# First steps of every engine in an order of their own, and split transposing transfers

**Profiler page.** The page is one execution under the profiler, slowest core; times in us unless marked ns, Lnnn a source line. Parts: engine busy times, 40 slices in busy tenths (PEclk is TensorE's granted clock), DMA queues, the critical chain, the costliest instruction groups (busy, mean ns, idle before and its releaser), DMA issues. The chain is left out here.

```text
span 1038.5 us, 26004 instructions
## 1 busy us (share of the span) xinstructions
PE 986.2 (95%) x8192; PEld 823.5 (79%) x8192; DVE 758.0 (73%) x1932; ACT 709.9 (68%) x1609; POOL 764.8 (74%) x1102
## 2 busy tenths in 40 slices
PE   0579999999999999999999999999999999999998
PEld 0347888888888888888888888888888888888887
DVE  4677778778777777877877777787787677777553
ACT  2567777776767677677676767767767677777654
POOL 4656777777777777777777777777777687776655
PEclk9989999999999999999999999999999999999999
DMA  5233344444344344334443434433443343443322
GB/s 179 58 72 71 74 97 86 79 92 88 82 87 102 73 91 95 87 79 91 91 80 86 102 75 90 94 87 81 89 93 78 86 95 75 91 100 67 78 62 62
DMA packets 229031, 89.46 MB, mean 86 GB/s; under 512 B 206112, under 2 KB 224032, under 8 KB 228896
## 3 DMA queue, kind: packets, MB, share of 16 engines
q1 hardware_dynamic: 222752, 71.01, 33.5%
q0 software_dynamic: 6144, 16.79, 5.3%
HBM read 20.65 MB, written 16.78 MB: 36 GB/s over the span
## 5 line engine op out<-in xcount | busy, mean ns | idle before, releaser
L447 POOL TENSOR_TENSOR hid_l<-hid,hid_h 128x512 f16<-128x512 f32 x192 | 222.5, 1160 | 14.5 <-ACT hid_h L616 12.4
L890 DVE SCALAR_TENSOR_TENSOR hid<-ps_u,sg 128x512 f32<-128x512 f32 x192 | 131.1, 683 | 114.2 <-POOL hid_l L447 94.6
L1068 PE MATMUL ps_g<-y_t,gate_w 128*128 128x256 f16 x1536 | 199.4, 273 | 0.3 <-ACT sg L610 0.3
L1068 PE MATMUL ps_u<-y_t,up_w 128*128 128x256 f16 x1536 | 199.1, 273 | 0.0
L1099 PE MATMUL ps_d<-down_w,hid_h 128*128 128x256 f16 x768 | 178.0, 273 | 1.5 <-POOL hid_l L447 1.5
L1099 PE MATMUL ps_d<-down_w,hid_l 128*128 128x256 f16 x768 | 178.0, 273 | 0.0
L1068 PEld LDWEIGHTS ps_g<-y_t,gate_w 128*128 128x128 f16 x1536 | 150.4, 98 | 30.3 <-issue 0.5
L1068 PEld LDWEIGHTS ps_u<-y_t,up_w 128*128 128x128 f16 x1536 | 150.3, 98 | 17.1
L366 POOL DMA_INDIRECT raw<-table,idx_all x128 | 135.4, 1058 | 27.5 <-issue 15.3
L555 ACT ACTIVATE sq_junk<-ps_k 128x256 f32<-128x256 f32 x128 | 48.7, 381 | 125.0 <-PE ps_k L995 125.0
L992 PE MATMUL ps_k<-wqkv_h,x_t 128*128 128x512 f16 x256 | 98.5, 385 | 34.7 <-DMA x_t<-x_hl 34.4
(11 more groups left out here) (95 smaller groups left out, 2271.2 us busy)
## 6 DMA issues: line engine op xcount, KB each, us to landing
out<-result SPq DMA_DIRECT2D x64, 256.0 KB
raw<-table,idx_all POOLq DMA_INDIRECT x128, 3.2
x_t<-x_hl SPq DMA_TRANSPOSE x64
o_t<-o_hl SPq DMA_TRANSPOSE x64, 3.9
y_t<-y_hl SPq DMA_TRANSPOSE x64, 3.1
wqkv_f<-w_qkv SPq DMA_DIRECT2D x1, 768.0 KB, 4.3
gate_i<-w_gate SPq DMA_DIRECT2D x1, 768.0 KB, 7.5
up_i<-w_up SPq DMA_DIRECT2D x1, 768.0 KB, 9.0
```

Of the source, the lines that this page charges most:

```text
L447: pool.tensor_tensor(hid_l[:, 2 * p:2 * p + 2, :], hid[:, p, :, :], hid_h[:, 2 * p:2 * p + 2, :], ALU.subtract).then_inc(hl_done, 1)
L890: dve.scalar_tensor_tensor(hid[:, p, :, :], ps_u[:, :, :], 0.5 / INT8, sg[:, n % 2, :, :], ALU.mult, ALU.mult).then_inc(hid_done, 1)
L1068: last = pe.matmul(dst[:, j, :], w[:, c, cols], y[:, half, c, :, :].rearrange("p t d -> p (t d)"), start=(half == 0 and j == 0 and c == 0) ...
```

**Starting point.**

| what | value |
| --- | --- |
| time, median of 3 runs | 1039.67 us (1038.92 to 1041.72) |
| profiled execution, its own time | 1040.81 us |
| its span in the profile | 1038.5 us |
| TensorE busy (matmul) | 986.2 us, 95% |
| VectorE, ScalarE, GpSimd busy | 758.0, 709.9, 764.8 us |
| granted TensorE clock, first five of 40 slices | 0.9, 0.9, 0.8, 0.9, 0.9 of full |
| o_t transfer, issue to landing, median of 64 | 3.9 us |
| y_t transfer, issue to landing, median of 64 | 3.1 us |

**Computes.**

```python
h = take(fake_quantize(weight), x)              # rows on a block-scaled e4m3-like grid
n = layernorm(h)
q, k, v = split(n @ W_qkv); q, k = rmsnorm(q), rmsnorm(k)
q, k = relu(q), relu(k)                         # per head of 16
kv = k^T v; out = (q @ kv) / (q @ sum(k) + 1e-6)
h = h + out @ W_out + b_out
m = layernorm(h)
h = h + (silu(m @ (w_gate/127)^T) * (m @ (w_up/127)^T)) @ (w_down/127)^T
```

**Change tried.** Every engine gets a function `opening()` that calls the stages of its first 12 to 15 steps in a list written out by hand; the loop over `step(s)` then starts at a later s, in the order of before within a step. On ScalarE, the first calls were `high_weights`, the output weights and the gate weights, and VectorE had `masks` and `low_weights` in its steps 0 and 8; now they stand at other places of the lists. The transposing transfers of x, o and y become two each, with a semaphore of their own for either half; what writes a half waits for the transfer of that half alone, and TensorE waits for both. The diff, cut to its core (the same for o and y as for x, the lists only by their beginnings):

```diff
-            def turn_x(g):
+            def turn_x_high(g):
                 sp.wait_ge(xh_done, g + 1)
+                if g >= 2:
+                    sp.wait_ge(kvp_done, TILES * (g - 1))
+                    sp.wait_ge(q_done, g - 1)
+                sp.dma_start_transpose(x_t[:, g % 2, 0:4, :],
+                                       x_hl[:, g % 2, 0, :, :, :].rearrange("p c t d -> p (c t d)")
+                                       ).then_inc(xh_turned[g % 2], 16)
+
+            def turn_x_low(g):
                 sp.wait_ge(xl_done, g + 1)
                 if g >= 2:
                     sp.wait_ge(kvp_done, TILES * (g - 1))
                     sp.wait_ge(q_done, g - 1)
-                sp.dma_start_transpose(x_t[:, g % 2, :, :],
-                                       x_hl[:, g % 2, :, :, :, :].rearrange("p s c t d -> p (s c t d)")
-                                       ).then_inc(x_turned[g % 2], 16)
+                sp.dma_start_transpose(x_t[:, g % 2, 4:8, :],
+                                       x_hl[:, g % 2, 1, :, :, :].rearrange("p c t d -> p (c t d)")
+                                       ).then_inc(xl_turned[g % 2], 16)
...
+            def opening():                       # SyncE
+                turn_x_high(0)
+                turn_x_low(0)
+                turn_x_high(1)
+                turn_x_low(1)
+                turn_o_high(0)
+                turn_o_low(0)
...
-            for s in range(NG + 8):
+            opening()
+            for s in range(12, NG + 8):
...
+            def opening():                       # GpSimd
+                gather(0, 1)
+                gather(0, 0)
+                gather(1, 1)
+                gather(1, 0)
+                block_scale(0)
+                gather(2, 0)
+                gather(2, 1)
+                sign_weights()
+                block_scale(1)
+                variance_1(0)
+                rstd_1(0)
+                offset_1(0)
+                block_scale(2)
+                gather(3, 1)
+                x_low(0)
...
+            def opening():                       # ScalarE
+                magic_number(0)
+                magic_number(1)
+                norm_1(0)
+                x_high(0)
+                bias_to_psum()
+                high_weights()
+                magic_number(2)
+                gate_weights()
+                norm_1(1)
+                key_square(0, 0)
...
+            def opening():                       # VectorE
+                block_max(0)
+                block_inverse(0)
+                scale_rows(0)
+                shift_rows(0)
+                block_max(1)
+                grid_rows(0)
+                row_values(0)
+                stats_1(0)
+                moments_1(0)
+                minus_mean_1(0)
...
+                scale_rows(2)
+                minus_mean_1(1)
+                low_weights()
...
+            def opening():                       # TensorE
+                project_kv(0, 0)
+                project_kv(0, 1)
+                project_q(0)
+                kv_product(0, 0)
+                kv_product(0, 1)
+                query_sums(0)
+                attend(0, 0)
+                attend(0, 1)
+                project_kv(1, 0)
...
-            for s in range(NG + 6):
+            opening()
+            for s in range(12, NG + 6):
...
-                pe.wait_ge(x_turned[g % 2], landed(g))
+                pe.wait_ge(xh_turned[g % 2], landed(g))
+                pe.wait_ge(xl_turned[g % 2], landed(g))
```

More of the change, by code:

```diff
@@ L322, in step @@
                 if live(g):
-                    turn_x(g)
+                    turn_x_high(g)
+                    turn_x_low(g)
                 g = s - 8
@@ L448, in hidden_low @@
                                    ALU.subtract).then_inc(hl_done, 1)
+            def opening():
[14 more added lines that the diff above has]
+                x_low(0)
+                variance_1(1)
+                rstd_1(1)
+                gather(3, 0)
+                offset_1(1)
+                gather(4, 0)
+                gather(4, 1)
+                key_variance(0)
+                key_rstd(0)
+                variance_1(2)
+                x_low(1)
+                block_scale(3)
+                query_eps(0)
+                block_scale(4)
+                rstd_1(2)
+                offset_1(2)
+                key_variance(1)
+                key_rstd(1)
+                x_low(2)
+                variance_1(3)
+                rstd_1(3)
+                gather(5, 0)
+                offset_1(3)
+                query_eps(1)
+                gather(6, 0)
+                gather(5, 1)
+                x_low(3)
+                variance_2(0)
+                key_variance(2)
+                key_rstd(2)
+                gather(6, 1)
+                variance_1(4)
+                rstd_2(0)
+                block_scale(5)
+                offset_2(0)
+                rstd_1(4)
+                y_low(0)
+                offset_1(4)
+                query_eps(2)
+                x_low(4)
+                variance_2(1)
+                rstd_2(1)
+                key_variance(3)
+                gather(7, 1)
+                block_scale(6)
+                key_rstd(3)
+                variance_1(5)
+                query_eps(3)
+                rstd_1(5)
+                offset_1(5)
+                offset_2(1)
+                gather(7, 0)
+                gather(8, 1)
+                y_low(1)
+                key_variance(4)
+                x_low(5)
+                block_scale(7)
+                key_rstd(4)
+                hidden_low(0, 0)
+                gather(8, 0)
+                variance_2(2)
+                variance_1(6)
+                rstd_2(2)
+                query_eps(4)
+                rstd_1(6)
+                offset_1(6)
+                gather(9, 0)
+                offset_2(2)
+                hidden_low(0, 1)
+                gather(9, 1)
+                x_low(6)
+                key_variance(5)
+                block_scale(8)
+                key_rstd(5)
+                hidden_low(0, 2)
+                y_low(2)
+                hidden_low(1, 0)
+                variance_1(7)
+                gather(10, 1)
+                variance_2(3)
+                rstd_1(7)
+                rstd_2(3)
+                offset_2(3)
+                offset_1(7)
+                query_eps(5)
+                hidden_low(1, 1)
+                key_variance(6)
+                variance_2(4)
+                y_low(3)
+                hidden_low(1, 2)
+                key_rstd(6)
+                rstd_2(4)
+                block_scale(9)
+                offset_2(4)
+                x_low(7)
+                query_eps(6)
+                variance_1(8)
+                gather(10, 0)
+                rstd_1(8)
+                gather(11, 1)
+                offset_1(8)
+                hidden_low(2, 0)
+                key_variance(7)
+                y_low(4)
+                block_scale(10)
+                hidden_low(2, 1)
+                key_rstd(7)
+                variance_1(9)
+                variance_2(5)
+                rstd_2(5)
+                hidden_low(2, 2)
+                rstd_1(9)
+                offset_2(5)
+                offset_1(9)
+                gather(11, 0)
+                x_low(8)
+                query_eps(7)
+                hidden_low(3, 0)
+                hidden_low(3, 1)
+                gather(12, 1)
+                gather(12, 0)
+                y_low(5)
+                key_variance(8)
+                hidden_low(3, 2)
+                key_rstd(8)
+                x_low(9)
+                block_scale(11)
+                variance_2(6)
+                rstd_2(6)
+                hidden_low(4, 0)
+                variance_1(10)
+                rstd_1(10)
+                offset_1(10)
+                offset_2(6)
+                block_scale(12)
+                query_eps(8)
+                gather(13, 1)
+                key_variance(9)
+                hidden_low(4, 1)
+                key_rstd(9)
+                x_low(10)
+                y_low(6)
+                hidden_low(4, 2)
+                variance_2(7)
+                rstd_2(7)
+                query_eps(9)
+                variance_1(11)
+                offset_2(7)
+                rstd_1(11)
+                hidden_low(5, 0)
+                y_low(7)
+                gather(13, 0)
+                offset_1(11)
+                key_variance(10)
+                hidden_low(5, 1)
+                gather(14, 1)
+                gather(14, 0)
+                variance_2(8)
+                key_rstd(10)
+                hidden_low(5, 2)
+                x_low(11)
+                block_scale(13)
+                rstd_2(8)
+                offset_2(8)
+                hidden_low(6, 0)
@@ L495, in step @@
                     hidden_low(g, 0)
-            for s in range(NG + 9):
+            opening()
+            for s in range(15, NG + 9):
                 step(s)
```

(352 more changed lines are left out.)

475 lines of the change are left out of this document (397 added, 78 removed).

**Predicted.** The prediction took TensorE to bound the kernel. About 9 us from the earlier first matmul and perhaps 3 us of shorter later waits, together 12 us, gave 1028 us, between 1018 and 1041.

**After the run.** Change in run time: -0.94%.

| | before | after |
| --- | --- | --- |
| median of the runs (four each) | 1039.34 us (1038.92 to 1041.72) | 1030.42 us (1028.07 to 1031.50) |
| profiled execution, its own time | 1040.81 us | 1028.07 us |
| its span in the profile | 1038.5 us | 1026.3 us |
| TensorE busy | 986.2 us | 985.4 us |

The ratio of after to before is 0.9906, with a 95% interval of 0.9883 to 0.993: 8.9 us less by the medians. The two spans differ by 12.2 us. In a second measurement of the same two kernels the medians were 1039.28 and 1028.50 us, 10.8 us less (see the fifth experiment).

What follows compares the result with a forecast made beforehand.

Steps and rivals of the forecast that it cites:

- main step: In the opening, conversions moved behind the first normalisation bring the first matmul from 34.4 to 25 to 26 us, about 9 us.
- That TensorE bounds the kernel and the repeated part is not touched: TensorE is busy from about 93 us; groups of 15.2 us keep their order, so any gain comes from the first 93 us.
- First matmul at 25 to 26 us, for 9 us: In the opening, the chain ending near 21.4 us plus 4.1 us of transfer starts TensorE earlier, worth about 9 us.
- The chain from the block maximum to the last transfer of x: In the opening, the same 13.4 us as before, started from about 8 us, ends near 21.4 us.
- Another 3 us, as shorter waits, from the interleaving and the earlier high halves: Behind the first matmul, in the first 93 us, perhaps 3 of 12.6 us of TensorE's later waits are won.
- The doubled transfers fit into the slack of 2 us that o_t had in the repeated part: In the repeated part, the second transfer of o costs at most 1.2 us of issue, inside 2 us of spare time.
- The rival that made the time 1059 us: Repeated part: halves cost nearly a whole each, one behind the other; o_t 2.5 us later, 31 us in all; slower 0.16.
- The forecast of 1028 us: Time of the whole kernel after the change, between 1018 and 1041 us; faster 0.77, same 0.07, slower 0.16.
- The predicted 12: Total gain in the first 93 us: about 9 us by the earlier first matmul and perhaps 3 us of later waits.

Runs made afterwards that it cites:

- the fifth experiment: The changed kernel itself, with nothing further altered, measured again beside the kernel before on another chip than the first four experiments: 1028.50 us, ratio 0.9897.

**Why the prediction was right in its main step, and where it missed.**

The main cause of the 8.9 us is the earlier first matmul. It moved from 34.4 to 24.6 us, and the repeated part, at 15.25 us for a group before and after, hands this on to the end. Moving the weight conversions and masks behind the first normalisation, with nothing else changed, took the kernel from 1039.6 to 1030.3 us. Putting them back in front in the changed kernel started the first matmul 7.0 us later and made the profiled span 7.2 us longer. All the rest of the change, the split included, adds little to that: in two measurements the changed kernel was 8.9 and 10.8 us below the kernel before, the moved conversions alone 9.3 us.

- **That TensorE bounds the kernel and the repeated part is not touched:** right. One instruction of the repeated part stands 12.0 us earlier, of 12.2 us between the spans.
- **First matmul at 25 to 26 us, for 9 us:** right, at 24.6 us, for 9.8. Inside it three things missed. The chain from the block maximum to the last transfer of x took 14.1 us (7.66 to 21.72), not 13.4: GpSimd had a gather of 1.1 us ahead of the low half of x, which began 1.65 us behind the high half, where it had been 0.08 us. The first half of x_t landed in 3.1 us, where the whole had taken 4.1. And x_t was not what ended the wait: the low halves of the weights, which VectorE computes in the new order just before they are needed, came last, at 24.56.
- **Another 3 us, as shorter waits, from the interleaving and the earlier high halves:** too large, and one mechanism was missing. From the first matmul to a fixed instruction of the repeated part the profile shows 2.2 us less: 1.5 us of idle time (12.6 to 11.1) and 0.7 us of busy time. Up to 100 us the idle time fell to 8.9 us, but 2.2 us came back between 100 and 200 us, nearly all at 141 to 160 us, where the list hands over to the loop and where there was none before. What the prediction did not see is TensorE's clock. In the profile of before it falls to half (1.2 GHz) three times between 54 and 86 us, each time around the end of a wait of 0.9 to 1.8 us for o_t. The stretches from 20 to 100 us lack 5.1 us of full clock in all; after, it falls once, and they lack 1.7 us. For the same matmuls TensorE was busy 232.1 us before and 231.4 after, but only 229.0 and 228.9 in two kernels whose profiles have no fall (the new order with whole transfers; the old order with split transfers). The 1.7 us of missing clock do not explain all of the 2.4 us between 231.4 and 229.0; the rest stays open.
- **What of this is the dense order itself:** little is shown. Beside the early start, with whole transfers, the order took the kernel from 1030.3 to 1027.7 us, and the 95% intervals of the two overlap a little (ratios up to 0.991 and from 0.9905). With split transfers it took it from 1029.3 to 1028.5 us, which lies within the spread. At a mean clock of 1.0, an execution with the order and whole transfers took 1026.3 us and one with the split and without the order 1026.6 us. So the runs show no sure gain of the dense order but that of fewer falls of the clock.
- **The doubled transfers fit into the slack of 2 us that o_t had in the repeated part:** right. A second one cost 1.2 us of issue, but in the step that was read the halves landed in 2.4 and 2.7 us, the whole in 4.2, and o_t had 2.3 us to spare, where it had 1.7. The rival that made the time 1059 us failed in its first condition, that a half costs nearly what a whole does to land (medians of 2.7 us over both halves, 3.0 us for the second, 3.9 us for the whole). Its sum was also a little off: 2.5 us later with 2 us spare are 0.5 us past the need, not 0.6, and 26 us in 52 groups, not 31.
- **The split was put into the 3 us together with the interleaving, without a size of its own:** alone, in the old order, it took the kernel to 1035.5 us, 4.1 us less. In the profiles that was 5.2 us: 1.9 us of idle time, and 3.3 us of busy time with a clock that did not fall in that execution. Beside the early start it was worth about 1 us, within the spread, and the clock falls there around other waits.
- **The forecast of 1028 us against 1030.42:** the interval of the ratio puts the gain between 7 and 12 us. The predicted 12 lies at its edge, and at the value of the two profiled spans, where after was the fastest of four. That these show 12.2 us is in part luck: the first matmul gave 0.8 us more than forecast, and what lies behind it 0.8 us less.

**What to carry to other kernels.**

When the repeated part keeps the bounding engine full, look at what stands ahead of its first instruction: one-time work, such as weight conversion, can often go behind the first tile's chain. Here such a gain was passed on about one for one, and seven moved calls had 9.3 us of it. While the pipeline fills, read the granted clock beside the waits: here a wait of one or two microseconds was at times followed by three at half the clock, so shortening it can pay more than its length (2.8 us less of waits for o_t went with 5.2 us less of span).

**What the runs showed of the hardware that was not expected.**

- **A fall of the clock is not fixed by the wait ahead of it.** In the changed kernel and in the same order with whole transfers TensorE waits 1.08 us for the silu, up to 65.09 and 65.23 us. In the first, the clock then falls, in the second it does not, though TensorE was busy for 0.92 us of the 2 us from 64 to 66 in both (TensorE's busy time is the second number behind the stretch, the granted clock the last but two):

```profile
66.00:68.00 2.00, 2.00 (x13) 1.81 (x12) 0.90 (x3) 0.92 (x2) 1.51 (x4) 0.53 0.07 17
68.00:70.00 2.00, 2.00 (x12) 1.46 (x11) 1.18 (x3) 2.00 (x5) 1.59 (x2) 0.62 0.10 23
```

```profile
66.00:68.00 2.00, 2.00 (x21) 1.88 (x19) 1.60 (x6) 0.77 (x2) 1.66 (x4) 1.00 0.38 73
68.00:70.00 2.00, 2.00 (x13) 1.06 (x11) 2.00 (x4) 2.00 (x5) 1.45 (x2) 1.00 0.01 4
```

- **The clock goes with the spread of the times of one kernel.** Of 24 executions of the kernel before beside the experiments, 11 had a mean granted clock of 0.994 or 0.995 and took 1039.0 to 1041.95 us, and 13 had 0.997 or 0.998 and took 1037.4 to 1039.6 us. The nine of the changed kernel all had 0.997 or 0.998.
- **The issue of a transposing transfer on SyncE takes 1.2 us for half a tile as for a whole one** (medians of 1.21 and 1.24 us, single ones up to 2.4 and 2.1 us), while its landing is shorter: 2.7 against 3.9 us for o_t, 2.4 against 3.1 for y_t.
- **The first matmuls run at the lower rate although the rows of the clock show 1.00.** From 25.02 to 25.45 us a matmul of 512 columns takes 0.43 us, start to start; in the repeated part of before, two of them start at 499.16 and 499.38, 0.22 us apart. The Trainium skill gives 426.7 and 215.7 ns for this ("TensorE: Matmul & The Clock Gate", Part 1), and the rows agree with both.
